# Turning a rounded hidden activation as 16-bit halves instead of 32-bit floats in an attention and feed-forward kernel

## The edit

`h_round` adds 1.5 * 2^23 + 26112 instead of 1.5 * 2^23. The low 16 bits of the result, read as a half-precision number, are then 1536 + n. `hq_turn` turns only these halves: its input is every second 16-bit element of `hr` (a step of 4 bytes), with a half-precision identity, into 512 half-precision columns of the same bank. `hqT_out` copies these as 256 words of 32 bits, without arithmetic, so `hqT` holds 1536 + n in half precision. The surplus of 1536 in every element is taken away in `down` by a fifth product, of a constant block (-1536/128 = -12) with the column sums of `w_downT`. These sums are made once: four products with ones in PE's step 7 (`w_column_sums`), behind `w_downT`, and a copy by ACT (`w_columns_out`), for which the first `project_up` now waits. POOL makes three constant blocks at the start.

```diff
+HALF_AT = 1536.0
+HALF_ROUND = ROUND + 26112.0
...
-        w_downT = sb("w_downT", [128, NC, D], BF16)
+        w_downT = sb("w_downT", [128, NC, D], F16)
+        w_columns = sb("w_columns", [128, D], F16)
...
-        hqT = sb("hqT", [128, 2, NC, 128], BF16)
+        hqT = sb("hqT", [128, 2, NC, 128], F16)
...
+            pool.affine_select(out=ident_h[:, :], in_=ones[:, :], compare_op=ALU.is_equal, fill=0.0,
+                               base=0, pattern=[[-1, 128]], channel_multiplier=1).then_inc(halves_made, 1)
+            pool.memset(ones_h[:], 1.0).then_inc(halves_made, 1)
+            pool.memset(shares_h[:], -HALF_AT / 128).then_inc(halves_made, 1)
...
-                pool.tensor_scalar(hr[:, p, :], h[:, p, :], h_fac[:, p, :], ROUND, ALU.mult, ALU.add).then_inc(hr_done, 1)
+                pool.tensor_scalar(hr[:, p, :], h[:, p, :], h_fac[:, p, :], HALF_ROUND, ALU.mult, ALU.add).then_inc(hr_done, 1)
...
+            def w_columns_out():
+
+                act.wait_ge(w_columned, 1)
+                act.activation(w_columns[:, :], ups[:, 0:D], ACT.Copy).then_inc(w_columns_ready, 1)
...
-                act.activation(hqT[:, p, :, :].rearrange("p c s -> p (c s)"), turned[:, :], ACT.Copy, bias=-ROUND).then_inc(hqT_done, 1)
+                act.activation(hqT[:, p, :, :].rearrange("p c s -> p (c s)").bitcast(F32), turned[:, 0:256], ACT.Copy).then_inc(hqT_done, 1)
...
                 t.run(k_out, -1)
+                t.once(w_columns_out, 7)
...
+            def w_column_sums():
+
+                pe.wait_ge(halves_made, 3)
+                pe.wait_ge(w_ready[DOWN], 1)
+                for c in range(NC):
+                    last = pe.matmul(ups[:, 0:D], ones_h[:, :], w_downT[:, c, :], start=(c == 0), stop=(c == NC - 1))
+                last.then_inc(w_columned, 1)
...
-                    pe.wait_ge(w_ready[DOWN], 1)
+                    pe.wait_ge(w_columns_ready, 1)
...
+                low = hr[:, p, :].bitcast(F16).rearrange("p (n two) -> p n two", two=2)[:, :, 0]
                 for c in range(NC):
-                    last = pe.transpose(turned[:, c * 128:(c + 1) * 128], hr[:, p, c * 128:(c + 1) * 128], ident_f[:, :])
+                    last = pe.transpose(turned_h[:, c * 128:(c + 1) * 128], low[:, c * 128:(c + 1) * 128], ident_h[:, :])
...
-                    last = pe.matmul(down_ps, hqT[:, p, c, :], w_downT[:, c, :], start=(c == 0), stop=(c == NC - 1))
-                last.then_inc(downed, 1)
+                    pe.matmul(down_ps, hqT[:, p, c, :], w_downT[:, c, :], start=(c == 0), stop=False)
+                pe.matmul(down_ps, shares_h[:, :], w_columns[:, :], start=False, stop=True).then_inc(downed, 1)
...
                 t.run(k_turn, -1)
+                t.once(w_column_sums, 7)
```

More of the change, by code:

```diff
@@ L149, in attention_feed_forward @@
         w_upT = sb("w_upT", [128, INNER], BF16)
-        w_downT = sb("w_downT", [128, NC, D], BF16)
+        w_downT = sb("w_downT", [128, NC, D], F16)
+        w_columns = sb("w_columns", [128, D], F16)
+        ones_h = sb("ones_h", [128, 128], F16)
+        shares_h = sb("shares_h", [128, 128], F16)
+        ident_h = sb("ident_h", [128, 128], F16)
         w_size = sb("w_size", [128, 3, INNER])
@@ L230, in attention_feed_forward @@
         ups = bank("ups")
+        turned_h = turned[:, :].bitcast(F16)
         xq_ps = gates[:, 0:128]
@@ L248, in attention_feed_forward @@
         w_consts = sem("w_consts")
+        halves_made, w_columned, w_columns_ready = sem("halves_made"), sem("w_columned"), sem("w_columns_ready")
         w_scaled = [sem("w_gate_scaled"), sem("w_up_scaled"), sem("w_down_scaled")]
```

## The computation

```
def _weight_quant(w):
    scale = 1.0 / jnp.clip(jnp.mean(jnp.abs(w)), 1e-05)
    return jnp.clip(jnp.round(w * scale), -1.0, 1.0) / scale
def _act_quant(x):
    scale = 127.0 / jnp.clip(jnp.max(jnp.abs(x), axis=-1, keepdims=True), 1e-05)
    return jnp.clip(jnp.round(x * scale), -128.0, 127.0) / scale
...
gate = silu(_act_quant(x) @ _weight_quant(w_gate).T)
up = _act_quant(x) @ _weight_quant(w_up).T
out = x + _act_quant(gate * up) @ _weight_quant(w_down).T
```

## Where the time went without the edit

| what | value |
|---|---|
| median of three runs | 195.81 us |
| the profiled execution | 195.36 us |
| its span, first to last instruction | 193.6 us |
| mean granted TensorE clock over the span | 0.958 of full speed |
| busy share: PE, DVE, ACT, POOL | 78%, 75%, 73%, 55% |
| chain that ended last, by engine | PE 62%, ACT 15%, DVE 8%, issue 7% |

### One profiled run, no edit

How to read it: one execution, slowest core, us unless ns; L and a number is a source line. 1 busy time by engine, 2 the same in 40 slices (tenths; PEclk the granted TensorE clock), 3 DMA queues, 4 the chain that set the end, 5 groups by cost and what they waited for, 6 DMA issues and landing times.

```text
span 193.6 us, 6058 instructions
## 1 busy us (share of the span) xinstructions
PE 150.7 (78%) x1842; PEld 98.0 (51%) x1871; DVE 145.4 (75%) x709; ACT 142.0 (73%) x234; POOL 107.1 (55%) x270
## 2 busy tenths in 40 slices
PE   0077888888888888888888888888888888786551
PEld 0043565555565555555565555555566664453241
DVE  2434165788888888888888888888888888999841
ACT  2165988888888888888888888888888887854320
POOL 4155448375757575757575757666665444545120
PEclk9999999999999999999999999999999999998555
DMA  1999950000000000000000000000000000001000
GB/s 30 293 320 325 328 174 5 2 0 5 14 17 14 17 15 14 19 15 19 14 17 14 19 14 17 15 20 14 17 14 17 15 17 14 17 14 32 14 17 27
DMA packets 12944, 9.59 MB, mean 50 GB/s; under 512 B 1008, under 2 KB 12272, under 8 KB 12912
## 3 DMA queue, kind: packets, MB, share of 16 engines
q1 hardware_dynamic: 11424, 8.39, 14.7%
q10 hardware_dynamic: 1488, 0.80, 1.5%
HBM read 7.09 MB, written 2.10 MB: 47 GB/s over the span
## 4 chain that ended last, share of the span: by engine, by line
PE 62%; ACT 15%; DVE 8%; issue 7%; POOL 1%; ACTq 0%; DVEq 0%; POOLq 0%
PE scores L685 18%; PE outs L702 15%; PE turned L760 9%; ACT hqT L572 8%; PE turned L662 7%; PE gates L736 6%; PE ups L772 4%; ACT xqT L555 4%; PE gates L674 2%; ACT probs L538 2%; DVE silu_g L945 1%; DVE h L955 1%; ACT kT L521 1%; DVE stats L895 1%; PE gates L728 1%
## 5 line engine op out<-in xcount | busy, mean ns | idle before, releaser
L538 ACT ACTIVATE probs<-scores,bias_all 128x2048 f32<-128x2048 f32 x32 | 62.8, 1962 | 0.0
L685 PE MATMUL scores<-qT,kT 32*128 32x512 f32 x256 | 37.4, 654 | 1.7 <-ACT probs L538 1.4
L702 PE MATMUL outs<-probs,v_ones 128*32 128x128 f32 x1024 | 34.6, 276 | 0.8 <-issue 0.8
L444 POOL TENSOR_SCALAR hr<-h,h_fac 128x512 f32<-128x512 f32 x32 | 22.0, 689 | 14.4 <-issue 9.2
L662 PE MATMUL turned<-ident_f,q_apart 128*128 128x128 f32 x128 | 20.7, 287 | 11.6 <-POOL q_apart L400 10.4
L702 PEld LDWEIGHTS outs<-probs,v_ones 128*32 128x32 f32 x1024 | 26.1, 109 | 4.6 <-issue 1.9
L426 POOL TENSOR_SCALAR xc<-x_all,neg 128x128 f32<-128x128 f32 x32 | 11.9, 373 | 29.3 <-DVE x_fac L938 28.0
L400 POOL TENSOR_SCALAR q_apart<-x_all,neg,rstd 128x128 f32<-128x128 f32 x32 | 14.2, 443 | 21.2 <-PE turned L662 20.2
L876 DVE RECIPROCAL denom_all<-outs 128x16 f32<-128x16 f32 x32 | 8.2, 258 | 22.6 <-PE outs L717 22.6
L572 ACT ACTIVATE hqT<-turned 128x512 bf16<-128x512 f32 x32 | 19.0, 593 | 8.4 <-PE turned L760 8.4
L521 ACT ACTIVATE kT<-gates 128x128 f32<-128x128 f32 x32 | 8.9, 277 | 22.1 <-PE gates L674 21.9
(11 more groups left out here) (81 smaller groups left out, 275.8 us busy)
## 6 DMA issues: line engine op xcount, KB each, us to landing
ctx_all<-in_ctx SPq DMA_DIRECT2D x1, 2048.0 KB, 14.6
result<-x_all SPq DMA_DIRECT2D x32, 64.0 KB, 1.5
ctx_all<-in_ctx SPq DMA_DIRECT2D x1, 1024.0 KB, 12.2
ctx_all<-in_ctx SPq DMA_DIRECT2D x2, 256.0 KB, 7.6
ctx_all<-in_ctx SPq DMA_DIRECT2D x1, 512.0 KB, 10.3
x_all<-in_x SPq DMA_DIRECT2D x1, 512.0 KB, 10.3
x_all<-in_x SPq DMA_DIRECT2D x2, 128.0 KB, 6.4
w_raw<-in_w_gate ACTq DMA_DIRECT2D x1, 256.0 KB, 7.4
```

Of the source, the lines that this page charges most:

```text
L444: pool.tensor_scalar(hr[:, p, :], h[:, p, :], h_fac[:, p, :], ROUND, ALU.mult, ALU.add).then_inc(hr_done, 1)
L538: act.activation(probs[:, p, :, :].rearrange("p h q -> p (h q)"), scores[:, :], ACT.Exp, bias=bias_all[:, t.at(k)], scale=SCALE).then_inc( ...
L685: last = pe.matmul(scores[:, 512 * g:512 * (g + 1)], kT[rows, p, :], qT[rows, p, :], start=True, stop=True)
L702: last = pe.matmul(sums_ps[32 * c:32 * (c + 1), 128 * r:128 * (r + 1)], pair[:, 32 * i:32 * (i + 1)], probs[:, p, 2 * (4 * r + c) + i, :], ...
```

## Timing with the edit

Change in run time: -2.6%.

The changed kernel took 191.05 us (median of four runs, 190.05 to 192.62) against 196.28 us before (195.73 to 196.8): a ratio of 0.974, 95% interval 0.970 to 0.979. The forecast was 191.6 us, range 189.8 to 194.4. A second measurement gave 191.08 us against 196.71 us, ratio 0.968 (0.960 to 0.975); it is told of at the end. (Ratios leave disturbed runs out.)

A forecast was written before the change was run, and what follows sets the result against it. Bound by a loop alternating between PE and ACT, neither full. Loop -3.67, first step without keys -0.21, column sums +0.65, end -1.0: -4.23 us from the 195.81 us median gives 191.6, range 189.8 to 194.4.

The forecast's parts named there:

- The turning: `hq_turn` on PE: four 16-bit blocks take 0.28 us instead of 0.49, a gain of 0.21 us a step.
- the 0.05 us of entry behind the scores: Part of `hq_turn`'s 0.49 us beyond its four blocks, kept in the 0.28; gain 0.26 us if it vanishes too.
- The fifth product: One more block behind `down` on PE, costing 0.057 us a step; a gap of 0.08 us might swallow it.
- The copy: ACT's `hqT` falls from 0.59 to about 0.40 us; costed at nothing in the loop, as `xqT` also needs `xq_turn`.
- The period: Time of one repeating step of the loop: from 4.95 us to 4.80.
- The column sums: Four products and ACT's copy, made once behind `w_downT`, delay `project_up` and `xq_turn`: 0.65 us charged.
- The first step without keys: DVE waits there for `sums_turn`, which stands behind `hq_turn`: another 0.21 us less.
- The end: Last batches, blocks at half speed: earlier last turning 0.45, 16 bits 0.42, copy 0.19, fifth product costs 0.11; about 1.0 us less.
- slow strided loads: Rival, chance 0.09: 16-bit blocks fetched with a step of 4 bytes load in 0.11 us or more; 197.6 us.
- Pairs halfway: Rival, chance 0.10: load and product together allow only about 0.083 us a block in the turning; 194.9 us.
- `silu` as the wait: Rival, chance 0.09: `k_turn` waits for `silu_g`, as both use one bank; 0.08 us lost each step, 193.5 us.
- More than the sum: Rival, chance 0.10: the gap behind `down` swallows the fifth product and part of the 0.65 us is hidden; 189.9 us.

The follow-up runs named there:

- experiment 1: Changed kernel with the turning reading 512 neighbouring half-precision numbers of `hr` instead of every second one (numbers turned are wrong): 189.84 us (one run), period 4.760.
- experiment 8: Changed kernel with `xq_turn` ahead of `k_turn` and `xqT` ahead of `hqT`, only in steps that still have keys: 189.23 us, ratio 0.965 to the kernel before.
- 9: Kernel of experiment 8 with `project_up` ahead of `hq_turn` and `h_product` ahead of the reciprocal, steps 9 to 31: 187.43 us, ratio 0.953 to the kernel before.
- 10: As 9, but `project_up` stands behind `k_turn`, just ahead of `sums_turn`: 191.32 us, ratio 0.973 to the kernel before, period 4.788.
- experiment 7: Kernel before the change with `xq_turn` ahead of `k_turn` and `xqT` ahead of `hqT` in all steps: 197.72 us, ratio 1.005, period 4.920.

## Review

### Why the prediction was right

The forecast of 191.6 us came out at 191.05, and its steps can be checked one by one. The sum, -4.23 us, was made from rows of the profiled execution, and between the two profiled executions -4.35 was measured. That they agree so closely has luck in it. The medians fell by 5.2 us (196.28 to 191.05) and, in the second measurement, by 5.6 (196.71 to 191.08), so the gain was probably forecast about 1 us too small. Between the two profiled executions this doesn't show, mainly because the products became fast at 16.94 us in that of before and at 20.94 in that of the changed kernel (last section).

- **The turning** was forecast at 0.28 us from 0.49, a gain of 0.21 a step. It became 0.23; with the 32-bit turning put back in the changed kernel the gain is 0.247. This is the one term of the loop that was mis-sized. Its price per block was right (0.057), but I had kept the 0.05 us of entry behind the scores; they vanished, as the upper bound of 0.26 allowed. The other bound, nothing won if the step of 4 bytes made the loads slow, is ruled out by experiment 1.
- **The fifth product**: 0.057 forecast, 0.055 when left out, 0.057 when added to the old turning. That rules out the case in which the gap behind `down` swallows it.
- **The copy** was costed at nothing in the loop; with the copy long again the period is 4.763, unchanged. The reason given, that `kT` with `xq_turn` takes as long as `hqT`, is what both timelines show.
- **The period** was forecast at 4.80 us; it is 4.763, by the 0.04 us of the entry. Over 23 periods that is 0.153 x 23 = 3.5 forecast and 0.190 x 23 = 4.4 measured (113.93 us before, 109.55 after).
- **The column sums** were forecast at 0.65 us; taken out, they gave 0.56. In the two profiles the first repeating `xqT` (step 9) is later by 0.98 us (45.96 to 46.94), of which 0.64 arose before step 6 (31.47 to 32.11), ahead of the sums. Versions with the same work and order up to there have the `xqT` of step 6 anywhere from 31.05 to 33.54, so this part is spread of the start and not a cost of the change.
- **The first step without keys** was forecast to give 0.21, and gave 0.24 (from `xqT` 159.89 to 164.48 before, 156.49 to 160.84 after).
- **The end** was forecast to give 1.0 us and gave about 0.76: from the `xqT` of step 32 to the end of the last `x_all` 30.14 us became 29.14, 0.24 of them being the step above. (The second profile of the changed kernel has 29.49 there, so some 0.35 of this is spread.) The forecast start of the last turning, 0.06 us behind its rounding, is what happened (182.63 + 0.69 = 183.32, then 183.38). What follows it was forecast to be shorter by 0.50 and is shorter by 0.56 (2.81 to 2.25 us up to the end of the last `x_all`). What leads to it, from the `down` of the batch two back, was to be shorter by 0.45 and is by 0.34 (184.63 to 187.22 before, 181.13 to 183.38 now): the rounding needs factors that DVE makes only behind the `x_all` that waits for `down`, and that one has the fifth product on top, 0.11 us at half speed. These two would make 0.90; 0.14 of it is lost further back. Most of that is the fifth product of an earlier batch at half speed: from the last `xqT` to the start of the `x_all` that waits for `down` were 1.40 us (179.44 to 180.84) and are 1.51 (175.83 to 177.34).

```profile
182.63 0.69 POOL L456 TENSOR_SCALAR hr<-h,h_fac 128x512 f32<-128x512 f32 x1 [1.47 <-issue]
...
183.38 0.61 PE L787 MATMUL turned<-ident_h,hr 128*128 128x128 f16 x4
```

So the sum came out at the profiled execution partly because errors cancel: the loop gave 0.9 us more than forecast, and start and end took 0.7 of it back (0.98 where 0.65, less 0.15 for the first turning, stood; 0.76 where 1.0 stood). Of what the start took, 0.64 is no cost of the change; without it the terms add up to about -5.0 us, near the -5.2 of the medians.

The rivals: **slow strided loads** fell in experiment 1. **Pairs halfway**, at 0.083 us a block, did not occur: the blocks are 0.055 to 0.057 apart, and there the trace differs from the 81 ns that the Trainium skill gives for a sustained pair ("TensorE: Matmul & The Clock Gate", section on the back-to-back issue gap); the streams here are of four or five blocks. **`silu` as the wait** came near, as worked out: `silu_g` ends at 102.77 and the load of `k_turn` starts at 102.97, 0.20 us, and no wait of `k_turn` for `silu_g` shows. **More than the sum** (189.9 us) did not occur: neither the fifth product nor the sums were hidden, and what the loop gave beyond the forecast came from the entry.

### What to carry to other kernels

Where two engines hand work to and fro, cost an edit by what lies between the handovers, and look for the path that ties with the one you shorten: the turning was worth its full 0.25 us a step, the copy beside it nothing while the order stayed. Where such a tie is left, look at what the tied path queues behind and move that (experiments 8 and 9), but follow the next user of each bank: in 10 the same step, moved elsewhere, gave the gain back. An order that suits the repeating steps can cost more at the end of the pipeline than it wins, and a step is compared by its period rather than by the total.

### What the runs showed of the hardware

**The moment at which the products become fast differs from run to run.** The group of score products lasts 2.09 us at first and 1.14 us later. Before, the second group was fast; after, only the third. First the kernel before, then the changed one:

```profile
18.12 1.14 PE L685 MATMUL scores<-qT,kT 32*128 32x512 f32 x8 [1.14 <-ACT probs L538]
```

```profile
17.61 2.09 PE L711 MATMUL scores<-qT,kT 32*128 32x512 f32 x8 [1.14 <-ACT probs L555]
...
22.48 1.14 PE L711 MATMUL scores<-qT,kT 32*128 32x512 f32 x8
```

The windows view doesn't show it: it gives a granted clock of 1.00 for 14 to 20 us of the changed kernel, a stretch that includes the slow group. That is no evidence of full speed. In the trace the first entry of the granted clock begins at 20.94 us (2.4 GHz until 174.54, 1.2 GHz from there), and a stretch without an entry is counted as full speed; so are the starts in the mean clocks of the pages. In the kernel before the first entry begins at 16.94. In every version the score groups that lie wholly ahead of its first entry last 2.09 us, and groups that lie wholly in an entry of 2.4 GHz 1.14. So the entry marks the rise; that the clock ahead of it is 1.2 GHz is taken from the groups' times, as no entry stands there. Ahead of the rise at 20.94 PE had run the slow group (17.61 to 19.70).

The later it comes, the later the repeating stretch begins. Up to the `xqT` of step 6 these versions do the same work in the same order:

| version | first entry of the granted clock, us | `xqT` of step 6, us |
|---|---|---|
| packed loads | 15.81 | 31.05 |
| 32-bit turning put back | 20.68 | 32.02 |
| after | 20.94 | 32.11 |
| no fifth product | 22.12 | 33.04 |
| no column sums | 23.98 | 33.48 |
| after, measured again | 24.02 | 33.54 |

The last row is the changed kernel measured once more, unedited:

> The changed kernel once more, on the chip of the runs beside it. Theory: period 4.765 us, ratio to the kernel before 0.974. The moment at which the products at the start become fast (18 us in the profile of the kernel before, 21 us in that of the changed kernel) is not tied to the change, so it may lie elsewhere in this profile and shift the time by up to 1 us. Rival: the change itself delays it; then it lies near 21 us again.

The moment came neither at 18 nor at 21 us but at 24. The period was 4.763 again, and the profiled execution took 192.78 us, 1.8 more than the first: 1.4 of it lie ahead of the `xqT` of step 6, and the rest at the end, where the clock fell 16.3 us behind the `xqT` of step 32 instead of 18.0. The change doesn't cause the late rise: the packed version, which differs from the changed kernel only in the step of 4 bytes, has it earlier than the kernel before. What sets the moment is open: it was not tried, and no edit here aims at it.

**The order moves the step of the column sums, not what they cost.** With `xq_turn` ahead (experiment 8) that step lasts 5.04 us from `xqT` to `xqT` (30.45 to 35.49), where it lasts 5.52 in the changed kernel. But without the sums the same order takes as much off the same step: 4.48 us in experiment 7 (32.29 to 36.77) against 4.96 in the kernel before (31.47 to 36.42). The sums cost 0.56 us in either order.

**What 9 gains over 8.** The medians differ by 1.8 us. In the two profiles 9 needs 1.4 us less from the `xqT` of step 9 to that of step 32 (47.41 to 155.11 against 44.66 to 153.79). The rest is within the spread of the start, which put the `xqT` of step 9 2.75 us apart in these two.
